# A two-layer transformer on eight cores: low halves on VectorE, all of w2 quantised on GpSimd, key copies and two loads moved

## The edit

- Loads 2 and 3 of the ternary weights are issued at the head of `project_qkv` instead of in ln1, the load of `b1` in `project_qkv` instead of in the feed-forward, and load 6 in the feed-forward instead of in `project_qkv`.
- In `project_qkv` ScalarE zeroes one half of `qs` by copying a broadcast zero, and GpSimd only the other. ScalarE copies the first five key picks ahead of the high half of unit 3. VectorE starts the products of a unit ahead of the low half of the unit before. The second quantising of w1 leaves this block. ScalarE ends it with a Gelu on one column.
- In the feed-forward the low halves move from GpSimd to VectorE, one block ahead of their use. VectorE quantises w1 at f = 0, 2 and 5, the latter two being those before whose work TensorE projects values. `quantise_last` is gone: GpSimd quantises all 16 chunks of w2, 5 in `project_qkv` and 11 here, one after the other.

```diff
-IN_PROJECTIONS = 7
-DOWN_EARLY = 6
-DOWN_LAST = 3
+IN_PROJECTIONS = 6
+DOWN_EARLY = 5
@@ layer_norm, sync
-                for n in range(1, STAGE_RING):
-                    load_ternary(sp, m, n)
+                load_ternary(sp, m, 1)
@@ project_qkv, sync
+            for n in range(2, STAGE_RING):
+                load_ternary(sp, m, n)
+            sp.dma_start(m.b1[:, :], m.d["b1T"]).then_inc(m.b1_loaded, 16)
             for n in range(STAGE_RING, IN_PROJECTIONS):
                 load_ternary(sp, m, n)
@@ project_qkv, scalar
+            act.wait_ge(zero_set, 1)
+            act.activation(q[0:ROWS, 1], zero[0:ROWS, 0:1].unsqueeze(1).broadcast_to([ROWS, PAIRS, NB * REP * QT]),
+                           ACT.Copy).then_inc(act_zeroed, 1)
+
+            def keep_k(n):
+                act.wait_ge(picked, n + 1)
+                act.activation(k_kept_at(n), m.bank[:, n % RING, :], ACT.Identity, bias=m.k_units[:, 0:1]).then_inc(k_kept, 1)
+
             for n in range(UN):
+                if n == UN - 1:
+                    for i in range(AHEAD):
+                        keep_k(i)
                 act.wait_ge(turned, n + 1)
                 act.activation(half[:, n, 0, :], rot[:, n % 2, :], ACT.Copy).then_inc(hi_done, 1)
...
+            for n in range(AHEAD, KP):
+                keep_k(n)
...
+            act.wait_ge(m.b1_loaded, 16)
+            act.activation(ready[:, :], m.b1[:, 0:1], ACT.Gelu)
@@ project_qkv, vector
             quantise(dve, m, 0)
-            for n in range(UN):
+            by_angles(0)
+            turn(0)
+            low(0)
+            by_angles(1)
+            turn(1)
+            for n in range(K_UNITS, UN):
+                by_angles(n)
+                low(n - 1)
                 turn(n)
-                low(n)
-            quantise(dve, m, 1)
-            dve.wait_ge(zeroed, 2)
+            low(UN - 1)
+            dve.wait_ge(pool_zeroed, 1)
+            dve.wait_ge(act_zeroed, 1)
@@ attention_and_ffn
-    QUANTISED_AT = (0, 3)
-    DOWN_AT = (0, 1, 3, 5, 7, 9)
-    LAST_AT = (8,)
+    QUANTISED_AT = (0, 2, 5)
@@ attention_and_ffn, gpsimd
-            for f in range(FC):
-                pool.wait_ge(hi_done, f + 1)
-                if f >= 2:
-                    pool.wait_ge(down_done, f - 1)
-                pool.tensor_tensor(hl[:, f % 2, :], h[:, f % 2, :], hh[:, f % 2, :], ALU.subtract).then_inc(lo_done, 1)
-                if f in DOWN_AT:
-                    quantise_down(pool, m, DOWN_EARLY + DOWN_AT.index(f))
+            for n in range(DOWN_EARLY, FC):
+                quantise_down(pool, m, n)
@@ attention_and_ffn, vector
+            def low(f):
+                dve.wait_ge(hi_done, f + 1)
+                if f >= 2:
+                    dve.wait_ge(down_done, f - 1)
+                dve.tensor_tensor(hl[:, f % 2, :], h[:, f % 2, :], hh[:, f % 2, :], ALU.subtract).then_inc(lo_done, 1)
+
             for f in range(FC):
+                if f in QUANTISED_AT:
+                    quantise(dve, m, 1 + QUANTISED_AT.index(f))
+                if f == 0:
+                    low(0)
...
                 for side in range(2):
+                    if side and f + 1 < FC:
+                        low(f + 1)
                     for u in early_maxima(f, side):
                         largest(u)
@@ attention_and_ffn, tensor, down(f)
-                if f < DOWN_LAST * DC:
-                    pe.wait_ge(m.down_quantised, f + 1)
-                else:
-                    pe.wait_ge(m.last_quantised, f // DC + 1 - DOWN_LAST)
+                pe.wait_ge(m.down_quantised, f + 1)
```

More of the change, by code:

```diff
@@ L1440, in quantise_down @@
     ins.then_inc(m.down_quantised, 1)
[L1443 to L1451, removed]
 def join_maxima(dve, m, h):
@@ L1509, in project_qkv @@
         RING = 4
+        AHEAD = 5
         block = ctx.enter_context(nc.Block())
@@ L1565, in _, with by_angles @@
                                          ALU.subtract).then_inc(w_low, 1)
-            def turn(n):
+            two = lambda x, b: x[:, b, :].rearrange("p (a t) -> p a t", a=2)
+            def by_angles(n):
                 b = n % 2
@@ L1576, in turn @@
                     dve.tensor_tensor(x2[:, b, :], m.bank[:, 2 * n + 1, :], m.sin1[:, tok], ALU.mult).then_inc(mults, 1)
-                    dve.wait_ge(mults, n + 1)
+                else:
+                    at = m.bank[:, 2 + n, :].rearrange("p (a t) -> p a t", a=2)
+                    every = lambda x: x[:, :].unsqueeze(1).broadcast_to([P, 2, QN])
+                    dve.tensor_tensor(two(x1, b), at, every(m.cosq), ALU.mult)
+                    dve.tensor_tensor(two(x2, b), at, every(m.sinq), ALU.mult).then_inc(mults, 1)
+            def turn(n):
+                b = n % 2
+                dve.wait_ge(mults, n + 1)
+                if n < K_UNITS:
                     dve.tensor_tensor(rot[:, b, :], x1[:, b, :], x2[:, b, :], ALU.add).then_inc(turned, 1)
                 else:
[L1580 to L1585, removed]
                     dve.wait_ge(lo_done, n - 1)
-                    dve.tensor_tensor(two(rot)[:, 0], two(x1)[:, 0], two(x2)[:, 1], ALU.subtract)
-                    dve.tensor_tensor(two(rot)[:, 1], two(x1)[:, 1], two(x2)[:, 0], ALU.add).then_inc(turned, 1)
+                    dve.tensor_tensor(two(rot, b)[:, 0], two(x1, b)[:, 0], two(x2, b)[:, 1], ALU.subtract)
+                    dve.tensor_tensor(two(rot, b)[:, 1], two(x1, b)[:, 1], two(x2, b)[:, 0], ALU.add).then_inc(turned, 1)
             def low(n):
@@ L1606, in _ @@
             q = m.qs[:, :, :, :, :].rearrange("p (g b) r h q -> p b g (r h q)", b=2)
-            for b in range(2):
-                pool.memset(q[(1 - b) * ROWS:(2 - b) * ROWS, b], 0.0).then_inc(zeroed, 1)
-            pool.wait_ge(zeroed, 2)
+            pool.memset(zero[:, :], 0.0).then_inc(zero_set, 1)
+            pool.wait_ge(zero_set, 1)
+            pool.memset(q[ROWS:2 * ROWS, 0], 0.0).then_inc(pool_zeroed, 1)
+            pool.wait_ge(pool_zeroed, 1)
             for n in range(DOWN_EARLY):
@@ L2149, in program @@
             m.staged = [m.sem(f"staged{k}") for k in range(2 * PIECES)]
+            m.b1 = sb("b1", [P, FC], F32, late)
+            m.b1_loaded = m.sem("b1_loaded")
             m.thr = sb("thr", [P, 2, 2], F32, late)
-            m.thr_done, m.below = m.sem("thr_done"), [m.sem("below_up"), m.sem("below_down"), m.sem("below_last")]
-            m.last_quantised = m.sem("last_quantised")
+            m.thr_done, m.below = m.sem("thr_done"), [m.sem("below_up"), m.sem("below_down")]
             m.up_quantised, m.down_quantised = m.sem("up_quantised"), m.sem("down_quantised")
```

24 lines of the change are left out of this document (10 added, 14 removed).

## The program it belongs to

```python
def _L1_attn_ref(x, wq, wk, wv, wo):         # 32 query heads, 8 key heads of 16
    q, k, v = heads(x @ wq.T), heads(x @ wk.T), heads(x @ wv.T)
    q, k = _apply_rope(q, cos, sin), _apply_rope(k, cos, sin)
    ...
    attn = jax.nn.softmax(scores + mask, axis=-1)
    return (attn @ v).transpose(0, 2, 1, 3).reshape(B, T, D) @ wo.T
...
def absmean_quant(w):
    scale = jnp.mean(jnp.abs(w))
    mask = (jnp.abs(w) >= scale * 0.7).astype(w.dtype)
    return jnp.sign(w) * mask
w1_q, w2_q = absmean_quant(w1), absmean_quant(w2)         # 2048 x 512 and 512 x 2048
h = jnp.einsum('bsd,fd->bsf', x, w1_q) + b1
h = jax.nn.gelu(h, approximate=False)
out = jnp.einsum('bsf,df->bsd', h, w2_q) + b2
```

## The kernel as it stood

| | |
|---|---|
| three runs | 671.81, 676.56, 687.25 us (median 676.56) |
| profiled execution | 671.15 us, its span 669.3 us on core 4, the slowest; the eight cores 661.8 to 669.3 |
| busy on core 4 | TensorE 570.8 us (85%), VectorE 500.3 (75%), ScalarE 344.3 (51%), GpSimd 304.0 (45%) |
| granted TensorE clock | 0.944 on core 4, 0.937 to 0.950 on all |

### One profiled run, no edit

The page is one execution under the profiler, slowest core; times in us unless marked ns, Lnnn a source line. Parts: engine busy times, 40 slices in busy tenths (PEclk is TensorE's granted clock), DMA queues, the critical chain, the costliest instruction groups (busy, mean ns, idle before and its releaser), DMA issues. The chain is left out here.

```text
span 669.3 us, 11659 instructions; the slowest of 8 cores (661.8 to 669.3 us)
## 1 busy us (share of the span) xinstructions
PE 570.8 (85%) x4477; PEld 357.2 (53%) x4477; DVE 500.3 (75%) x729; ACT 344.3 (51%) x505; POOL 304.0 (45%) x232
## 2 busy tenths in 40 slices
PE   0699879999999999996999988864487677879996
PEld 0567436777777777672555555431334455534443
DVE  5899873799988777862599999987778557678313
ACT  1734235798868666861464444441534422245772
POOL 0354382643432433002887777751399888400000
PEclk9899989999999999998999999987677789999999
DMA  8489084899999999963366554550981330010000
GB/s 239 154 239 299 3 190 124 268 321 302 322 310 327 321 304 319 327 191 131 95 211 194 166 161 152 170 157 17 282 299 41 109 93 3 1 66 1 4 2 32
DMA packets 43917, 116.28 MB, mean 174 GB/s; under 512 B 7771, under 2 KB 8539, under 8 KB 39376
## 3 DMA queue, kind: packets, MB, share of 16 engines
q1 hardware_dynamic: 33936, 89.66, 41.7%
q0 software_dynamic: 8960, 25.63, 13.4%
q10 hardware_dynamic: 960, 0.18, 0.2%
HBM read 99.23 MB, written 19.43 MB: 177 GB/s over the span
## 5 line engine op out<-in xcount | busy, mean ns | idle before, releaser
L702 POOL DMA_INDIRECT ex_xg<-rows_scratch,m_tokens x64 | 80.4, 1256 | 118.0 <-PE bank L853 95.9
L792 DVE SCALAR_TENSOR_TENSOR ex_wl<-m_ex_stage,ex_wh 128x2048 f16<-128x2048 f32 x32 | 73.4, 2294 | 22.8 <-ACT ex_wh L723 19.2
L65 PE MATMUL bank<-ex_xT,ex_wh 128*128 128x256 f16 x256 | 69.8, 272 | 0.5
L67 PE MATMUL bank<-ex_xT,ex_wl 128*128 128x256 f16 x256 | 69.8, 273 | 0.0
L66 PE MATMUL bank<-ex_xT,ex_wh 128*128 128x256 f16 x256 | 69.8, 273 | 0.0
L1807 DVE TENSOR_REDUCE m_mx<-bank 128x1 f32<-128x512 f32 (+2 forms) x96 | 49.1, 553 | 26.8 <-PE bank L1919 14.9
L1044 POOL DMA_INDIRECT la_parts<-y_scratch,m_slots x48 | 60.4, 1258 | 13.4 <-issue 13.1
L723 ACT ACTIVATE ex_wh<-m_ex_stage 128x2048 f16<-128x2048 f32 x32 | 60.9, 1904 | 4.2 <-PEq L261 4.2
L1782 ACT ACTIVATE m_stage<-bank 128x1024 f32<-128x1024 f32 (+3 forms) x64 | 41.0, 651 | 19.0 <-PE bank L1939 11.7
L65 PE MATMUL bank<-ex_wh,ex_hh 128*128 128x512 f16 x128 | 48.5, 379 | 0.0
L66 PE MATMUL bank<-ex_wl,ex_hh 128*128 128x512 f16 x128 | 48.5, 379 | 0.0
(11 more groups left out here) (303 smaller groups left out, 1541.9 us busy)
## 6 DMA issues: line engine op xcount, KB each, us to landing
m_ex_stage<-in_WE SPq DMA_DIRECT2D x34, 1024.0 KB
y_scratch<-ex_y SPq DMA_DIRECT2D x32, 512.0 KB
m_x<-in_x SPq DMA_DIRECT2D x16, 256.0 KB, 4.2
la_side<-in_w1T SPq DMA_DIRECT2D x8, 512.0 KB, 7.6
la_side<-in_w2T SPq DMA_DIRECT2D x8, 512.0 KB, 7.3
m_stage<-in_w1T SPq DMA_DIRECT2D x4, 1024.0 KB, 10.1
m_stage<-in_w2T SPq DMA_DIRECT2D x4, 1024.0 KB, 12.3
rows_scratch<-ln_xt SPq DMA_DIRECT2D x8, 256.0 KB, 2.3
```

Of the source, the lines that this page charges most:

```text
L65: pe.matmul(out, w_hi, x_hi, start=start, stop=False, **kw)
L67: return pe.matmul(out, w_lo, x_hi, start=False, stop=stop, **kw)
L702: pool.indirect_dma_start(xg[:, t % XR, :], None, m.rows_dram, bass.IndirectOffsetOnAxis(ap=m.tokens[:, at:at + 1], axis=0), **bound).then ...
L792: dve.scalar_tensor_tensor(wl[:, i % WR, :], stage[:, i % SR, :], WS, wh[:, i % WR, :], ALU.mult, ALU.subtract).then_inc(w_lo, 1)
```

## A guess before measuring

The prediction saw a chain of waits with no engine full before, and GpSimd bounding the changed loop. Its terms, -3.2 - 5.9 - 5.8 + 1 = -13.9 us, taken from 674.2, gave a forecast of 660 us, range 648 to 673.

## Measured

The edit saved 2.7% of the run time.

Five runs of the changed kernel have a median of 656.85 us (655.63 to 674.65), five of the kernel before 676.56. The ratio is 0.973, with a 95% interval of 0.971 to 0.976: faster.

The account below looks back on a forecast made before the run.

Parts of the forecast that it names:

- Entry, -3.2 forecast: From ln1 into `project_qkv`: without SP's two long issues the block starts at 482.8, 3.2 us earlier.
- Projections, -5.9 forecast: `project_qkv`: earlier key copies let the block end at 520.2 instead of 526.1, by ScalarE's Gelu, 5.9 us less.
- The Gelu's price of 1.5: End of `project_qkv`: table load of 1.28 us and some 0.2 for one column, with nothing counted back in the loop.
- Loop, -5.8 forecast: Feed-forward loop: GpSimd's chunks let `down(15)` end 59.8 us after the start, instead of 65.6 before: 5.8 us less.
- GpSimd becomes the bound: Feed-forward from about f = 10: GpSimd's chain takes 58.9 us; TensorE stands about 1.8 us in each of six late blocks.
- Clock, +1 forecast: After the loop: a slow entry into the softmax part at a lower clock adds 1 us (0 to 3).
- The port taken whole: Rival in the loop: each low half costs GpSimd 0.43 us, each quantising 3.0; total -9.5, 665 us; chance 0.25.
- The rule against the change: w2's chunks in the loop: the skill's ratio of 1.96 favours VectorE and would make eleven GpSimd chunks 20 us, no bound.

Follow-up runs that it names:

- The loads alone: The kernel before, with only loads 2 and 3 of the ternary weights moved to the head of `project_qkv`: ratio 0.998 [0.995, 1.000].
- The keys alone: The kernel before, with only ScalarE's first five key copies put ahead of the high half of unit 3: ratio 1.001 [0.998, 1.003].
- f = 9: Changed kernel without closing Gelu, w2's first load before the picks, w1 quantised at f = 1, 3, 5, last w2 chunk on VectorE: loop 61.6 us.
- f = 5: Changed kernel without closing Gelu, w2's first load before the picks, last w2 chunk on VectorE: ratio 0.976 [0.973, 0.980], loop 59.4 us.
- four at f = 8: The changed kernel, with the last four chunks of w2 back on VectorE: ratio 0.976 [0.972, 0.980], loop 60.2 us.
- the twins: The changed kernel, with an unneeded second 128x256 subtraction behind each low half on VectorE: loop 57.7 us on three cores, 60.1 on two, 63.8 on one.
- The loop alone: The kernel before, with only the feed-forward loop changed and ten chunks on GpSimd there: ratio 0.988 [0.985, 0.991], loop 57.0 us on the mean.
- the kernel with w2's load first: The changed kernel without the Gelu ending the projections and with w2's first load ahead of the picks: 654.78 us, ratio 0.971 [0.964, 0.977].

## Review

### Why the prediction came out as it did

The time lies 3 us below the forecast, within the range; the sum on record was -13.9, the slowest cores differ by -15.5. That it came so near is in part luck, for the terms were off in both directions: on the mean of the cores the three stages gave 16.5 us where 14.9 were put down, the entry less and the loop more. By its steps:

- **Entry, -3.2 forecast.** Right: 15.6 us on all cores, -3.4 on core 4, -1.7 on the mean. The loads alone show it.
- **Projections, -5.9 forecast.** -5.4: 34.7 us against the 34.2 put down. The keys alone show that GpSimd's sixth chunk ended the block before, as the prediction read. Now the end is shared: on core 1, where w2's load landed late, the fifth chunk ends the block. The Gelu's price of 1.5 measured 1.2, and it bought nothing, as the text had said of the loop.
- **Loop, -5.8 forecast: the step that was off.** It measured -8.5 on core 4, -9.4 on the mean. Its reason, "GpSimd becomes the bound", from about f = 10 on and by 1.8 us a block, holds on six cores, but from f = 12 on and by 2.2 us in all; on two cores no chunk is waited for. Two terms were mis-sized. GpSimd's price for a low half, 0.2 us each, is 0.04: eleven chunks took 47.3 + 7.1 for the three quantisings (7.8 put down) + 0.6, 55.0 in all instead of 57.9. And TensorE's and VectorE's chain, put at 50 to 53, takes some 54.9 by itself on the six cores and 57.3 on the two: 15 blocks of 2.55 were counted, but the last three take 3.3 to 4.6 with their extra maxima and the joining, and on the two cores the first 13 us run at 0.61. So the chains end within 2.2 us of each other, and which is last depends on the clock at the start. Moving chunks from GpSimd to VectorE lengthened the loop or left it (f = 9: 61.6 against 61.5; f = 5: 59.4 against 57.0; four at f = 8: 60.2 against 57.1).
- **Clock, +1 forecast.** The rest of the span is 77.7 as before. What the text missed has the other sign: behind each of the two waits that the change removes the clock was low, up to 3.4 us of work together on core 4. It had read the 2.75 and 2.27 us and not the clock of the next seven.
- **The port taken whole.** The Trainium skill (SBUF — State Buffer, "Who interferes with whom") has VectorE and GpSimd exclude each other for a whole instruction. The trace agrees for the long ones: on core 1 an instruction of GpSimd that began 0.4 us into VectorE's two-input one of 2.35 took 3.38 instead of 1.57. For 128x256 it doesn't: GpSimd went on at 0.04 us each, and VectorE took 0.52 on the mean of core 1 and 0.63 on core 4, up to 1.21, instead of 0.42.
- **The rule against the change.** The Trainium skill (GPSIMD Engine Reference, "Elementwise — side-by-side cycle accounting") has elementwise work belong on VectorE. Here VectorE was the dearer place, where nothing covered the work: with four chunks at f = 8 on VectorE the loop is 3.0 us longer than with them on GpSimd.

What stays open: why three cores bore the twins (6.8 us of work) for 0.6 us and three others for 3.0 to 6.7, and why the loop's first 13 us run at 0.61 on two cores of the changed kernel. With the twins the clock differs in the same order as the lengths, but what set it off on one core and not on another wasn't separated. And no run took nothing but a chunk from GpSimd. The loop alone, with a chunk and a quantising less, took 54.9 us on its fastest core but 57.0 on the mean, so whether the 2.2 us can be had is not shown.

### What to carry to other kernels

Where one engine feeds another through a few buffers, the longest single absence costs more than the sum of its work tells: sixteen small instructions of 0.4 us lengthened the loop by 0.6 us on half of the cores (and used up 2.1 us of waiting), and the quantisings of 3.6 us, moved out of their cover, cost 4.5. Put long steps where the consumer has other work (the quantisings beside Gelu and the value projections), and look at the clock behind each wait of TensorE, not only at the wait. When two chains end within two us of each other, moving work from one to the other bought nothing here. A loop that takes the same time on all cores can still be bound by one chain on some and by the other on the rest, so read the waits of more than the slowest core.

### What the hardware showed

- A two-input instruction of VectorE on 128x256 costs GpSimd 0.04 us on the mean, and VectorE itself up to 0.8 (a low half took 0.42 to 1.21, a twin of fp16 halves 0.28 to 1.24).
- Waits of TensorE of 2.3 to 3.1 us at f = 3 and f = 8 were followed by a stretch of 6 or 7 us at a granted clock of 0.76 to 0.87. It is no rule: a wait of 3.17 us in the kernel with w2's load first left it at 1.00 on core 0, and so did the waits in the loop's later part, up to 1.81, on core 1 of the changed kernel.
- A table load of ScalarE of 1.28 us is free where another engine's work of 3.6 us stands ahead of the same consumer, and costs 1.2 at a block's end, by the two kernels with and without it.
